# Signals per tile in the norms, early context keys and values, and stacked q and k in three reads

**Profile.** The page is one execution under the profiler, slowest core; times in us unless marked ns, Lnnn a source line. Parts: engine busy times, 40 slices in busy tenths (PEclk is TensorE's granted clock), DMA queues, the critical chain, the costliest instruction groups (busy, mean ns, idle before and its releaser), DMA issues.

```text
span 275.1 us, 4797 instructions
## 1 busy us (share of the span) xinstructions
PE 198.5 (72%) x1906; PEld 123.9 (45%) x1908; DVE 173.4 (63%) x428; ACT 117.6 (43%) x184; POOL 82.0 (30%) x124
## 2 busy tenths in 40 slices
PE   8999999498845422944578999999987989123560
PEld 3799995353633122522333455454453636111340
DVE  0522358564587899566696888881227524889894
ACT  2811014117044632360025787779943370227652
POOL 8061005990730082860122222122005100510002
PEclk9975579779995555596555999999999999857555
DMA  7990000000000000169987000000000000000002
GB/s 207 376 236 1 0 2 1 0 2 0 2 0 0 1 1 1 60 213 158 258 146 89 4 2 4 4 3 4 3 2 0 2 2 0 0 0 0 2 1 76
DMA packets 12246, 12.84 MB, mean 47 GB/s; under 512 B 1552, under 2 KB 11280, under 8 KB 12224
## 3 DMA queue, kind: packets, MB, share of 16 engines
q1 hardware_dynamic: 11712, 12.44, 18.6%
q0 software_dynamic: 512, 0.10, 0.2%
HBM read 8.77 MB, written 3.67 MB: 45 GB/s over the span
## 4 chain that ended last, share of the span: by engine, by line
PE 45%; DVE 28%; ACT 7%; POOL 6%; DMA 6%; issue 5%; SPq 1%; another core or an unknown queue 0%; POOLq 0%; DVEq 0%; ACTq 0%
PE ps L1440 6%; PE ps L1418 3%; DMA KU<-bounceK 3%; DVE stats L724 3%; DMA QS<-NSTA 2%; PE ps L1245 2%; PE ps L1389 2%; PE ps L1118 2%; POOL rstd L443 2%; PE ps L1234 2%; DVE hmax L919 2%; DVE X L738 2%; ACT X L539 2%; PE ps L1451 2%; PE ps L1374 2%
## 5 line engine op out<-in xcount | busy, mean ns | idle before, releaser
L443 POOL TENSOR_TENSOR rstd<-varp,half 128x4 f32<-128x4 f32 x12 | 12.2, 1018 | 93.6 <-DVE varp L732 93.6
L1389 PE MATMUL ps<-KU,QS 48*128 48x512 bf16 (+3 forms) x128 | 18.5, 357 | 11.2 <-DMA KU<-bounceK 9.1
L671 ACT ACTIVATE HH<-ps 128x1024 f32<-128x1024 f32 x20 | 19.9, 1022 | 13.1 <-PE ps L1374 13.1
L1374 PE MATMUL ps<-cornerB,pickrowsB 64*128 64x128 bf16 (+1 forms) x320 | 23.0, 224 | 0.0
L975 DVE TENSOR_REDUCE negm<-ps 128x2 f32<-128x1024 f32 x16 | 19.3, 1218 | 5.6 <-PE ps L1374 5.3
L671 ACT ACTIVATE KU<-ps 128x1024 f32<-128x1024 f32 x20 | 20.0, 1030 | 5.7 <-PE ps L1374 5.7
L539 ACT ACTIVATE X<-RES,nbias,rstd 128x128 f32<-128x128 f32 x24 | 9.9, 482 | 25.0 <-POOL nbias L446 25.0
L1374 PEld LDWEIGHTS ps<-cornerB,pickrowsB 64*128 64x128 bf16 x320 | 16.5, 106 | 8.5 <-issue 3.1
L527 POOL DMA_DIRECT2D QS<-NSTA x16 | 9.3, 580 | 34.6 <-ACT NSTA L666 34.6
L1418 PE MATMUL ps<-QS,KU 51*128 51x512 bf16 (+3 forms) x128 | 16.4, 319 | 1.6 <-DMA QS<-NSTA 0.7
L977 DVE TENSOR_REDUCE negm<-ps 128x2 f32<-128x768 f32 x16 | 15.2, 953 | 3.2 <-PE ps L1374 3.1
(11 more groups left out here) (243 smaller groups left out, 480.5 us busy)
## 6 DMA issues: line engine op xcount, KB each, us to landing
QS<-bounceQ SPq DMA_DIRECT2D x4, 288.0 KB, 6.3
KU<-bounceK SPq DMA_DIRECT2D x4, 288.0 KB, 7.6
K<-in_consts SPq DMA_DIRECT2D x1, 836.0 KB, 10.1
W<-in_wT SPq DMA_DIRECT2D x1, 832.0 KB, 6.9
bounceQ<-scratch SPq DMA_DIRECT2D x2, 384.0 KB, 5.9
bounceK<-scratch SPq DMA_DIRECT2D x2, 384.0 KB, 6.2
R<-in_rows SPq DMA_DIRECT2D x1, 704.0 KB, 7.7
XTQ<-in_xT SPq DMA_DIRECT2D x1, 512.0 KB, 3.3
```

The lines of the kernel that those rows point to most:

```text
L443: power = nc.gpsimd.tensor_tensor(rstd[:, sl], varp[:, sl], half[:, sl], ALU.pow)
L671: nc.scalar.activation(probabilities(m), banks(place2(m)).rearrange("p a b -> p (a b)"), ACT.Exp, scale=SCALE).then_inc(sem("aexp_ready"), 1)
L1374: last = mm(o[:, :, HALF * a:HALF * (a + 1)], pickrowsB[half, 2 * which + a, :], cornerB[half, 2 * which + a, :].unsqueeze(1).to_broadcast ...
L1389: mm(s[:, u, at:at + P * (i + 1)], QS[rows, pair, tile(t0 + i)], KS[rows, pair, t0 * P:(t0 + i + 1) * P], start=at == 0, stop=False, skip_ ...
```

**Starting point.**

- measured, median of 3 (range): 276.97 us (275.42 to 277.75)
- profiled execution, its own time: 276.99 us
- span of its trace: 275.1 us
- TensorE matmul busy: 198.5 us, 72%
- VectorE busy: 173.4 us, 63%
- ScalarE busy: 117.6 us, 43%
- GpSimd busy: 82.0 us, 30%
- chain that ended last, by engine: TensorE 45%, VectorE 28%, ScalarE 7%, GpSimd 6%, DMA 6%, issue 5%

**Reference program.**

```python
x = _layernorm(x + _L0_attn_ref(x, ...))      # linear ("flow") attention with sigmoid q and k
x = _layernorm(x + _L0_xattn_ref(x, ctx_1024, ctx_1024, ...))  # softmax over 32 context tokens
x = _layernorm(x + _L0_ffn_ref(x, ...))       # 128 -> 512 -> 128, int8 weights, uint8 activations
x = _layernorm(x + _L1_attn_ref(x, ...))      # causal softmax attention
x = _layernorm(x + _L1_xattn_ref(ctx_1024, ctx_1024, x, ...))  # softmax over the context again
x = _layernorm(x + _L1_ffn_ref(x, ...))       # ternary weights, 8-bit activations

# in both cross-attentions
q, k, v = query @ Wq.T + bq, ctx @ Wk.T + bk, ctx @ Wv.T + bv  # no biases in layer 1
p = softmax(where(mask, -inf, q @ k.T / sqrt(8)))
out = (p @ v) @ Wo.T + bo
```

**Change tried.** Each tile's normalisation now raises the signal, on ScalarE (batch 0, in ln_apply) and in the same way on VectorE (batch 1), so the counts are four times as high, and TensorE's transposes wait for one tile at a time. The context's keys and layer 0's values are projected in front of the key-value products of the first attention, and masked there; layer 1's values stay behind the output projection. The stacked q and k are read in pieces of 4, 4 and 8 heads, each with one semaphore for q and k.

```diff
-STACKED = (slice(0, 2), slice(2, PAIRS))
+STACKED = (slice(0, 2), slice(2, 4), slice(4, PAIRS))
...
-                                         ).then_inc(sem(f"{name}_stacked{b}{part}"), 16)
+                                         ).then_inc(sem(f"stacked{b}{part}"), 16)
...
-                    last = nc.scalar.activation(X[(l + 1) % 2][:, t, :], RES[:, t, :], ACT.Identity,
-                                                bias=nbias[:, t:t + 1], scale=rstd[:, t:t + 1])
-                last.then_inc(sem("ln_applied0"), 1)
+                    nc.scalar.activation(X[(l + 1) % 2][:, t, :], RES[:, t, :], ACT.Identity,
+                                         bias=nbias[:, t:t + 1], scale=rstd[:, t:t + 1]).then_inc(sem("ln_applied0"), 1)
...
+            act.wait_ge(sem("xk_psum"), 2)
+            for n in range(2):
+                nc.scalar.activation(xk[:, n, :], ps[:, 7, n * 64:n * 64 + 64], ACT.Identity,
+                                     bias=C[:, 3:4] if n == 0 else 0.0).then_inc(sem("xk_ready"), 1)
...
-            for n in range(2):
-                act.wait_ge(sem("xk_psum"), 2)
-                nc.scalar.activation(xk[:, n, :], ps[:, 7, n * 64:n * 64 + 64], ACT.Identity,
-                                     bias=C[:, 3:4] if n == 0 else 0.0).then_inc(sem("xk_ready"), 1)
             act.wait_ge(sem("xv_psum"), 2 * B)
-            nc.scalar.copy(vrow[:, 1, :, :], split(ps[:, 6, B * D:2 * B * D], D)).then_inc(sem("xv_saved"), 1)
+            nc.scalar.copy(vrow[:, 1, :, :], split(ps[:, 6, D:(B + 1) * D], D)).then_inc(sem("xv_saved"), 1)
...
-                    dve.wait_ge(sem("xv_saved"), 1)
-                    step(nc.vector.tensor_tensor(vrow[:, 0, :, :], split(ps[:, 6, 0:B * D], D),
+                    dve.wait_ge(sem("xv_psum"), B)
+                    step(nc.vector.tensor_tensor(vrow[:, 0, :, :], split(ps[:, 6, D:(B + 1) * D], D),
...
                 nc.vector.tensor_tensor(v, v, heads(comp[:, b, :]), ALU.mult).then_inc(sem("vcomp_ready"), 1)
+            block_keys(0)
+            block_values(0)
...
             int8_scales("w2n", False, FC)
-            block_keys(0)
-            block_values(0)
             cross(1, 0)
...
             def transpose_x(l, b):
-                pe.wait_ge(sem(f"ln_applied{b}"), l)
                 for i in range(TB):
+                    pe.wait_ge(sem(f"ln_applied{b}"), TB * (l - 1) + i + 1)
                     last = nc.tensor.transpose(first_bank(l, b)[:, tile(i)], X[l % 2][:, b * TB + i, :], k("ident"))
...
+            def context_keys():
+                pe.wait_ge(sem("con_clipped"), B)
+                for n in range(2):
+                    mm(ps[:, 7, n * 64:n * 64 + 64], w(f"xk{n}"), CT[:, :], start=True, stop=True).then_inc(sem("xk_psum"), 1)
+
+            def context_values(n):
+                if n == 0:
+                    pe.wait_ge(sem("con_clipped"), 1)
+                    pe.wait_ge(sem("w_loaded"), 16)
+                    pe.wait_ge(sem("ctx_loaded"), 16)
+                    pe.wait_ge(sem("ctxrep_ready"), 1)
+                for b in range(B):
+                    mm(ps[:, 6, tile(1 + b)], CR[:, b, :, :].rearrange("p a k -> p (a k)"), w(f"xv{n}"),
+                       start=True, stop=True).then_inc(sem("xv_psum"), 1)
+
             def linear_out(b):
+                pe.wait_ge(sem(("vb_ready", "xk_ready")[b]), b + 1)
                 pe.wait_ge(sem("kvm_ready"), b + 1)
...
             pe.wait_ge(sem("ones_set"), 1)
+            context_values(0)
+            context_keys()
             pe.wait_ge(sem("v_biased"), B)
             key_values(0)
             conserved(1, 0)
             key_values(1)
             linear_out(0)
             linear_out(1)
-            pe.wait_ge(sem("w_loaded"), 16)
             attention_tail(0)
...
-            pe.wait_ge(sem("ctx_loaded"), 16)
-            for n in range(2):
-                mm(ps[:, 7, n * 64:n * 64 + 64], w(f"xk{n}"), CT[:, :], start=True, stop=True).then_inc(sem("xk_psum"), 1)
-            pe.wait_ge(sem("ctxrep_ready"), 1)
-            for n in range(2):
-                for b in range(B):
-                    mm(ps[:, 6, tile(2 * n + b)], CR[:, b, :, :].rearrange("p a k -> p (a k)"), w(f"xv{n}"),
-                       start=True, stop=True).then_inc(sem("xv_psum"), 1)
+            context_values(1)
             pe.wait_ge(sem("identB_ready"), 1)
             cross(1, 0)
...
-                if n < NU and n % (UNITS * H // QUAD) in (0, UNITS):
-                    name = f"stacked{n // (UNITS * H // QUAD)}{int(n % (UNITS * H // QUAD) > 0)}"
-                    pe.wait_ge(sem("q_" + name), 32)
-                    pe.wait_ge(sem("k_" + name), 32)
+                if n < NU and n % UNITS == 0 and n // UNITS % (H // QUAD) < len(STACKED):
+                    name = f"stacked{n // (UNITS * H // QUAD)}{n // UNITS % (H // QUAD)}"
+                    pe.wait_ge(sem(name), 64)
```

More of the change, by code:

```diff
@@ L387, in _ @@
                                          bounce[b, u].rearrange("r d s n -> (d s) r n")[:, pairs, :]
-                                         ).then_inc(sem(f"{name}_stacked{b}{part}"), 16)
+                                         ).then_inc(sem(f"stacked{b}{part}"), 16)
             for b in range(B):
-                sp.wait_ge(sem(f"ln_applied{b}"), 6)
+                sp.wait_ge(sem(f"ln_applied{b}"), 6 * TB)
                 sp.dma_start(out[b].rearrange("(t p) d -> p t d", p=P), X[0][:, b * TB:(b + 1) * TB, :]
@@ L450, in ln_pool @@
                     for b in range(B):
-                        pool.wait_ge(sem(f"ln_applied{b}"), l + 1)
+                        pool.wait_ge(sem(f"ln_applied{b}"), TB * (l + 1))
                         nc.gpsimd.tensor_tensor(XB[:, batch(b), :], X[(l + 1) % 2][:, batch(b), :],
@@ L733, in layer_norm @@
                 if first_batch:
-                    dve.wait_ge(sem("ln_applied0"), l + 1)
+                    dve.wait_ge(sem("ln_applied0"), TB * (l + 1))
                     first_batch()
@@ L737, in layer_norm @@
                 for t in range(TB, NT):
-                    last = nc.vector.tensor_scalar(X[(l + 1) % 2][:, t, :], RES[:, t, :], mv[:, t, 0:1], rstd[:, t:t + 1],
-                                                   ALU.subtract, ALU.mult)
-                last.then_inc(sem("ln_applied1"), 1)
+                    nc.vector.tensor_scalar(X[(l + 1) % 2][:, t, :], RES[:, t, :], mv[:, t, 0:1], rstd[:, t:t + 1],
+                                            ALU.subtract, ALU.mult).then_inc(sem("ln_applied1"), 1)
             def attn_residual(l, order):
@@ L894, in _ @@
                        lambda: nc.vector.tensor_reduce(fs[:, 2:3], X[0][:, batch(0), :], AX.XY, ALU.max).then_inc(sem("xmax_ready"), 1))
-            dve.wait_ge(sem("ln_applied1"), 2)
+            dve.wait_ge(sem("ln_applied1"), 2 * TB)
             nc.vector.tensor_reduce(fs[:, 3:4], X[0][:, batch(1), :], AX.XY, ALU.max).then_inc(sem("xmax_ready"), 1)
@@ L959, in _ @@
                     else:
-                        dve.wait_ge(sem("ln_applied1"), 3)
+                        dve.wait_ge(sem("ln_applied1"), 3 * TB)
                     nc.vector.tensor_tensor(rest[:, n, :], bank(2 * n + b), C3[:, 0, sl], ALU.subtract
@@ L1020, in _ @@
             layer_norm(4, attn_residual(4, 3), lambda: ternary_input(0))
-            dve.wait_ge(sem("ln_applied1"), 5)
+            dve.wait_ge(sem("ln_applied1"), 5 * TB)
             ternary_input(1)
```

**Predicted.** Two handoffs, not a busy engine, were taken to bound the kernel where the change acts: -4.3 - 0.7 + 1.4 - 3.7 - 1.3 = -8.6 us, so 268.4 us, range 264.8 to 272.2.

**Outcome.** The edit saved 3.5% of the run time.

The changed kernel takes 267.98 us, the median of 4 runs (264.86 to 268.36), against 277.36 us for 4 runs of the kernel before (275.42 to 277.95). The ratio is 0.965, with a 95% interval of 0.956 to 0.974. The profiled execution took 267.76 us, its span is 265.9 us (before: 275.1 us).

What follows compares the result with a forecast made beforehand.

Steps and rivals of the forecast that it cites:

- The scores' wait: First cross-attention: with keys and values masked during the first attention, scores wait only for the queries, starting near 49 us; about 4.3 us gained.
- The clock: First cross-attention: TensorE no longer idles before the scores, so its clock should hold; 0.7 us gained.
- The price: First attention: four moved matrix products stand in front of the key-value products, where TensorE is busy and slow; 1.4 us charged.
- The middle piece: Stacked K read: the middle piece should land before unit 5, saving 3.7 of the 4.40 us TensorE stood there.
- The last piece: Stacked K read: lands about as before or slightly later, when units 5 to 9 have just been worked off.
- The signals per tile: Norms before both cross-attentions and the first feed-forward: three transposes hide behind each norm, about 0.45 us each, 1.3 us gained.
- Nothing before the second self-attention: Norm before the second self-attention: GpSimd's fill is the longer path, so signals per tile gain nothing there.
- The slower end that was feared: Four more transfers delay batch 1's writes and maxima rows, early products stall key-values by 6 us: 278.7 us; slower 0.03.

**Why the prediction was right, and where its terms were off.**

The main cause of the gain is the early projection and masking of the context for the first cross-attention: its stage, from the first norm's residual to the second's, fell from 35.66 to 29.16 us, 6.5 of the 9.2 us between the two traces. With the context alone put back late, and the other two parts kept, the stage took 35.72 us. Reading the stacked q and k in three pieces gave 2.4 us, the signals per tile 1.0 us (0.2 us of them within the 6.5), and up to the first residual the changed kernel lost 0.8 us. The forecast, 8.6 us to 268.4 us, met 267.98 us; in these traces the clock gave more than its term and the moved products cost less, while the middle piece gave less, and these errors made up for one another: that the total came so close is partly luck.

- **The scores' wait, said to be 4.3 us: right.** Before, the scores started 13.04 us behind the first residual, since VectorE masked the values only after the weight scales. Now they start 8.40 us behind it, as soon as the queries are there. With the early context but one signal per batch they start 8.73 us behind it, so the context alone moves them by 4.31 us. Not tried: masking ahead of the weight scales, with the products left late. VectorE worked off those scales from 47.79 to 50.33 us, so in that order the masks might end some 2.5 us earlier (an estimate from these two times).
- **The clock, added as 0.7 us with no row behind it: too small.** The stage gained 6.50 us and the scores' start 4.64 us of it; the other 1.86 us lie behind the start. Before, TensorE idled for 3.65 us ahead of the last transposes and then ran the first scores at a granted clock of 0.50 (53.29 to 56.05 us), the lower of its two levels (1.2 GHz): eight records took 0.76 us, after the change 0.46 us at 1.00 (49.44 to 50.90 us), the upper one (2.4 GHz). In the kernel before, with only that idle time filled with products whose results are thrown away, the mean granted clock of the stage went from 0.90 to 1.00 and the stage lost 1.69 us, 0.46 us of it ahead of the scores and 1.23 us behind their start. The remaining 0.63 us of the 1.86 are not shown to be the clock's: with the wait filled, TensorE waited 1.37 us for VectorE's two steps behind the scores' maxima (0.30 and 1.07 us), in the changed kernel 0.56 us (0.24 and 0.32 us). The Trainium skill, page "TensorE: Matmul & The Clock Gate", section "Why this matters for your kernels", advises against idle gaps between bursts of products because the clock falls back; the traces agree, with 0.90 against 1.00.
- **The price, said to be 1.4 us: too small for the moved products themselves, open in net.** The moved products took 1.73 us in front of the key-value products, at half clock, which is more than was charged. But the first residual came only 0.79 us later: the clock rose at about 37 us in both traces, and the products that follow (3.48 us before) then had more of their work at the high clock (2.50 us). That is one pair of traces: in the three kernels with the early products the first residual came at 35.84, 38.61 and 41.04 us, in the three without at 40.25, 40.36 and 40.57 us, so the net price stays open.
- **The middle piece, credited with 3.7 of TensorE's 4.40 us: too large.** The step that failed is reading the gain from TensorE's wait. TensorE runs ahead of VectorE, which still had maxima to take while TensorE stood; VectorE itself was idle for 2.52 us. From unit 0 to the second pass the stage fell from 16.04 to 13.69 us, and with the reads alone back in two pieces it took 16.05 us, with VectorE idle for 2.26 us. The last piece cost nothing: unit 10 waits only for VectorE (0.37 us).
- **The signals per tile, said to be 1.3 us: nearly right, 1.0 us.** With one signal per batch put back, the stages behind the three norms grew by 0.21, 0.48 and 0.33 us; whole times do not resolve that. A signal at every tile costs VectorE nothing here: the four tiles of the third norm took 2.05 us in both traces. The Trainium skill, page "VectorE: DVE Perf Modes", section "The DRAIN you can't avoid", says that a semaphore after each operation costs nothing extra; those 2.05 us agree.
- **Nothing before the second self-attention: right.** There the transposes spread as elsewhere, and the first write of q to HBM is issued 6.82 us earlier than before (107.63 against 114.45 us), but GpSimd's fill and with it the first stacked read only 6.19 us (115.20 against 121.39 us). The other 0.6 us end in the wait for the fill.

The slower end that was feared (four more transfers holding up batch 1's writes and the maxima rows) did not come: from the second pass to the fourth residual the kernel takes 63.26 us, before 63.51, and the early products put off the key-value products by 1.73 us, not by the 6 us feared.

**What to carry to other kernels.**

Where a fast engine waits for data and a slower one works behind it, look at the idle time of the slower engine for the gain of earlier data, not at that of the one whose wait is listed (here 2.4 us were gained, with 2.5 us of VectorE's idle time and 4.4 us of TensorE's). Work that depends on no earlier layer belongs ahead of the wait it ends, and an idle TensorE is paid twice if the products behind the gap run at the lower clock, as here, where filling the gap was worth 1.69 us in its stage. When runs scatter by as much as a part is worth, put that part back alone and compare stages, from marker to marker.

**What the runs showed of the hardware that was not expected.**

TensorE ran at a granted clock of 0.50 for 10 to 20 us while it was busy throughout (4.00 of 4.00 us from 22 to 26 us in every trace); in the kernel before the clock fell at about 17 us, during products of 128x16. By the windows' mean clocks it rose again at about 29 us in one trace, at about 35 us in another and at 37 to 38 us in the other four. The first residual came anywhere from 35.84 to 41.04 us. That spread of 5.2 us is more than the reads and the signals are worth together (3.4 us), and it does not follow the change: the earliest and the latest both have the context early. What sets the end of that stretch was not tried. A second surprise is that in the one trace with the filled gap the second self-attention, from its second pass to the fourth residual, took 65.35 us with a longer stretch at half clock, against 62.72 to 63.51 us in the other five. Whether the filling brought that about is open: it is the trace of one execution of 277.19 us, and two others of the same kernel took 271.6 us.
